# Two channel norms of a vision tower: centred values from TensorE in four PSUM banks instead of a VectorE subtraction

## The chip, the cores and the metric
One core of a Trainium2 chip runs the whole program. The metric is the device time of one execution in microseconds; the kernel before took 907.34 us (median of three).

## What is computed
A small vision tower: patch embedding, two window-attention blocks with their multilayer perceptrons, a linear state-space mixer, and a mixture of experts. The activations have 64 channels and 2 x 2 x 3137 tokens. The change touches the two last layer norms: the one ahead of the experts, without gain, and the one behind them, with gain and bias and a residual.

```python
def _layernorm(x, axis=-1, eps=1e-05):
    m = jnp.mean(x, axis=axis, keepdims=True)
    v = jnp.var(x, axis=axis, keepdims=True)
    return (x - m) / jnp.sqrt(v + eps)
...
def _layer_norm(x, gamma, beta):                       # inside the experts' part
    mu = jnp.mean(x, axis=-1, keepdims=True)
    var = jnp.var(x, axis=-1, keepdims=True)
    return (x - mu) * jax.lax.rsqrt(var + LN_EPS) * gamma + beta
...
h = h + _L0_attn_ref(_layernorm(h, axis=-1), ...)      # the mixer
h = h + _L0_ffn_ref(_layernorm(h, axis=-1), ...)       # the experts; in it x is the normed h
# its last line: out = _layer_norm(out + x, gamma, beta)
```

## The kernel before
Activations lie with channels on partitions: two groups of 64 channels make 128 partitions, and 6274 columns hold the tokens. The tail of the kernel works through the columns in 14 chunks of 448 (`CH`) and a last one of 2 columns (the class tokens), `NCH + 1` = 15 in all. A mean over channels is a mean over partitions, so TensorE does it: a product with `mean_ones` (1/64 in each group's square of 128 x 128) puts the mean of each token on all its partitions. A constant `centre` (the identity less `mean_ones`) is in the same table; the mixer uses it. A float32 product appears in the profile as two matmul passes with a weight load each.

Every stage is an `nc.Block()` with one function per engine. The order on each engine is the order of the code, and semaphores are set by hand. Nothing is scheduled automatically. `tail` (L1578) runs the mixer, then `channel_norm` as `cn1` on `H1` (the tile `X`), the router, the experts, and `channel_norm` as `cn2` on `Y` (the tile `f_cols`), whose results are stored.

In `channel_norm`, step k does this on each engine; `q` is k mod 4:

- TensorE: the mean product of chunk k into one of two banks `ps_mean` (L956), then the product of the squares of chunk k-1 into one of two banks `ps_var` (L962).
- VectorE: `centred` = chunk less mean (L1007), then `finish` of chunk k-2.
- ScalarE: `Square` of `centred` (L983), then of chunk k-1 `Ln` of the variance (L989) and `Exp` of minus half of that (L992), which is the reciprocal root `rstd`. `Square`, `Ln` and `Exp` are in one table set, loaded once at the start.

`finish` is `ffn_in` in the first norm: a multiply into `X3` (tile `spare`, L1600) and the sum of the chunk before for the router (L1604). In the second norm it is `final`: `scaled = centred * gamma * rstd` (L1617), then `res = scaled + beta + H1` (L1620). SyncE stores each `res` (L1623). `done` counts finished chunks. A trace merges `cn1` and `cn2` and leaves out buffer numbers, as in `cn_centred`.

The mixer has a norm of its own with the same three activations, `mix_sq`, `mix_lnv`, `mix_rstd` (L1203, L1241, L1244). Its `Square` and its multiply (L1270) read the centred values in PSUM.

Of the kernel before, what the change touches and what calls it, by code (L numbers as in the profile page):

```python
# [10 lines left out]
ALU = mybir.AluOpType  # L11
ACT = mybir.ActivationFunctionType
AX = mybir.AxisListType
ds = bass.ds
# [58 lines left out]
def wait(eng, sem, value):  # L73

    if isinstance(value, int) and value <= 0:
        return
    eng.wait_ge(sem, value)  # L77
# [823 lines left out]
def extent(k):  # L901

    return (CLS, 2) if isinstance(k, int) and k == NCH else (k * CH, CH)
# [11 lines left out]
            clear_spent(nc)  # L915


def channel_norm(nc, name, src, con, finish, product=None, after_product=None, on_pool=None, out_dma=None, setup=None):

# [1 line left out]
    with ExitStack() as ctx:  # L923
        sb = lambda nm, shape, dt=F32: ctx.enter_context(nc.sbuf_tensor(f"{name}_{nm}", shape, dt))
        pb = lambda nm, shape, dt=F32: ctx.enter_context(nc.psum_tensor(f"{name}_{nm}", shape, dt))
        sem = lambda nm: ctx.enter_context(nc.semaphore(f"{name}_{nm}"))
        centred = [sb(f"centred{i}", [P, CH]) for i in range(4)]
        square = [sb(f"square{i}", [P, CH]) for i in range(4)]
        lnv = [sb(f"lnv{i}", [P, CH]) for i in range(2)]
        rstd = [sb(f"rstd{i}", [P, CH]) for i in range(4)]  # L930
        eps = sb("eps", [P, 1])
        ps_mean = [pb(f"ps_mean{i}", [P, 512]) for i in range(2)]
        ps_var = [pb(f"ps_var{i}", [P, 512]) for i in range(2)]
        ps_x = [pb(f"ps_x{i}", [P, 512]) for i in range(2)]
        eps_set = sem("eps_set")
        mean_ps = sem("mean_ps")
        centred_ready = sem("centred_ready")
        square_ready = sem("square_ready")
        var_ps = sem("var_ps")
        ln_ready = sem("ln_ready")  # L940
        rstd_ready = sem("rstd_ready")
        done = sem("done")
        extra_ps = sem("extra_ps")
        extra_done = sem("extra_done")
        inner = sem("inner")
        stored = [sem(f"stored{i}") for i in range(4)]
        ones = con("mean_ones")
        is_live = lambda k: live(k, NCH + 1)
        with nc.Block() as block:
            @block.tensor  # L950
            def _(pe):
                def step(k, q):
                    if is_live(k):
                        at, n = extent(k)
                        wait(pe, centred_ready, k - 1)
                        nc.tensor.matmul(ps_mean[q % 2][:, 0:n], ones, src[:, ds(at, n)], start=True, stop=True).then_inc(mean_ps, 1)  # L956
                    if is_live(k - 1):
                        at, n = extent(k - 1)
                        v = (q - 1) % 4
                        pe.wait_ge(square_ready, k)  # L960
                        wait(pe, ln_ready, k - 2)
                        nc.tensor.matmul(ps_var[v % 2][:, 0:n], ones, square[v][:, 0:n], start=True, stop=True).then_inc(var_ps, 1)  # L962
                    if product is not None and is_live(k - 3):
                        at, n = extent(k - 3)
                        pe.wait_ge(done, k - 2)
                        wait(pe, extra_done, k - 4)
                        product(at, n, ps_x[(q - 3) % 2]).then_inc(extra_ps, 1)

                chunks(pe, step, NCH + (1 if product is None else 3))

            @block.scalar
            def _(act):

                nc.scalar.add_instruction(mybir.InstLoadActFuncSet(name=nc.get_next_instruction_name(), engine=mybir.EngineType.Activation,
                                                                   act_func_set_id=LN_EXP_SET, ins=[], outs=[]))
                act.wait_ge(eps_set, 1)

                def step(k, q):
                    if is_live(k):
                        at, n = extent(k)  # L980
                        act.wait_ge(centred_ready, k + 1)
                        wait(act, var_ps, k - 3)
                        nc.scalar.activation(square[q][:, 0:n], centred[q][:, 0:n], ACT.Square).then_inc(square_ready, 1)  # L983
                    if is_live(k - 1):
                        at, n = extent(k - 1)
                        v = (q - 1) % 4
                        act.wait_ge(var_ps, k)
                        wait(act, rstd_ready, k - 2)
                        nc.scalar.activation(lnv[v % 2][:, 0:n], ps_var[v % 2][:, 0:n], ACT.Ln, bias=eps[:]).then_inc(ln_ready, 1)  # L989
                        act.wait_ge(ln_ready, k)  # L990
                        wait(act, done, k - 4)
                        nc.scalar.activation(rstd[v][:, 0:n], lnv[v % 2][:, 0:n], ACT.Exp, scale=-0.5).then_inc(rstd_ready, 1)  # L992

                chunks(act, step, NCH + 1)

            @block.vector
            def _(dve):
                nc.vector.memset(eps[:], EPS).then_inc(eps_set, 1)
                if setup is not None:
                    setup(dve)  # L1000

                def step(k, q):
                    if is_live(k):
                        at, n = extent(k)
                        dve.wait_ge(mean_ps, k + 1)
                        wait(dve, done, k - 3)
                        nc.vector.tensor_tensor(centred[q][:, 0:n], src[:, ds(at, n)], ps_mean[q % 2][:, 0:n], ALU.subtract).then_inc(centred_ready, 1)  # L1007
                    if is_live(k - 2):
                        at, n = extent(k - 2)
                        v = (q - 2) % 4  # L1010
                        dve.wait_ge(rstd_ready, k - 1)
                        finish(dve, k - 2, v, at, n, centred[v], rstd[v], done, inner, stored)
                    if after_product is not None and is_live(k - 4):
                        at, n = extent(k - 4)
                        dve.wait_ge(extra_ps, k - 3)
                        after_product(at, n, ps_x[q % 2]).then_inc(extra_done, 1)

                chunks(dve, step, NCH + (2 if product is None else 4))

            if on_pool is not None:  # L1020
                @block.gpsimd
                def _(pool):
                    def step(k, q):
                        pool.wait_ge(done, k + 1)
                        on_pool(*extent(k))
                    chunks(pool, step, NCH)

            if out_dma is not None:
                @block.sync
                def _(sp):  # L1030
                    def step(k, q):
                        sp.wait_ge(done, k + 1)
                        out_dma(sp, q, *extent(k)).then_inc(stored[q], 16)
                    chunks(sp, step, NCH)
                    for q in range(4):
                        sp.wait_ge(stored[q], 16 * ((NCH + 4 - q) // 4))
# [698 lines left out]
```

## Time and profile before

| | |
|---|---|
| runs | 907.31, 907.34, 908.63 us, median 907.34 |
| the profiled execution | 905.31 us, of which the traced span is 903.4 |
| busy, share of the span | TensorE 90%, VectorE 68%, ScalarE 76%, GpSimd 56% |
| first norm (`cn1`) | from 770.6 to 800.4 us |
| experts | up to 869.1 us |
| second norm (`cn2`) | from 869.4 to the end of the span |

Times in the trace are microseconds from the start of the span. A row of a timeline gives start, duration, engine, line, operation, what is written and what is read, and behind it in brackets how long the engine had stood idle and what released it. PE is TensorE's matmul, DVE is VectorE, ACT is ScalarE, SPq is SyncE's queue. Starts on one engine can be closer together than a duration: the next instruction begins before the last has left the pipeline. So the pace of an engine is read from starts. The granted clock is given as a share of full rate, 1.00 for 2.4 GHz and 0.50 for 1.2 GHz.

### The profile page before, as it was taken

The page shows a single profiled execution, that of the slowest core. Times are in us where ns is not written, and L with a number is a line of the kernel's source. Part 1 is how long each engine was busy: PE and PEld are TensorE (multiplying, and loading weights), DVE is VectorE, ACT ScalarE, POOL GpSimd, SP SyncE. Part 2 cuts the span into 40 slices and gives each one's busy share as a digit, 9 for nine tenths or more (in the row PEclk, how much of TensorE's full clock was granted, in tenths as well). Part 3 has the DMA queues.
Part 4 walks back from the last instruction along what each step waited for, and adds up shares of the span by engine and source line. Part 5 has one row for each costly group of instructions (what it writes and reads, how often), then busy time and mean ns, then how long its engine had stood idle before and what let it go on. Part 6 is the DMA issues. An engine that isn't in the chain of part 4 may idle for free. (4 is left out here: it accounts for less than half of the span.)

```text
span 903.4 us, 26898 instructions
## 1 busy us (share of the span) xinstructions
PE 810.8 (90%) x10538; PEld 477.6 (53%) x10538; DVE 618.6 (68%) x1392; ACT 683.9 (76%) x1326; POOL 505.0 (56%) x577
## 2 busy tenths in 40 slices
PE   6789999999999799699999999997998698838996
PEld 2257666666666433477667776764333244323342
DVE  3648888888878311488887888885125998778348
ACT  4568889888887766688888889877666767745667
POOL 5068887887887100598788878972742758000000
PEclk9999999999999799799999999998999989867999
DMA  3000000000000000000000000000100000000003
GB/s 107 1 2 3 3 3 3 3 3 4 3 3 3 1 1 1 2 3 4 2 4 2 4 3 3 3 3 3 57 0 2 0 1 0 0 0 1 1 21 123
DMA packets 4068, 8.61 MB, mean 10 GB/s; under 512 B 834, under 2 KB 3112, under 8 KB 3944
## 3 DMA queue, kind: packets, MB, share of 16 engines
q1 hardware_dynamic: 3944, 6.90, 2.3%
q8 instruction: 85, 1.39, 0.6%
q14 instruction: 39, 0.32, 0.1%
HBM read 3.68 MB, written 3.21 MB: 8 GB/s over the span
## 5 line engine op out<-in xcount | busy, mean ns | idle before, releaser
L753 POOL TENSOR_TENSOR at_prob<-at_prob,at_mx 98x784 f32<-98x784 f32 x128 | 192.3, 1502 | 89.4 <-DVE at_mx L665 89.2
L660 DVE TENSOR_TENSOR at_prob<-at_ps_s,table 98x784 f32<-98x784 f32 x128 | 124.7, 975 | 83.0 <-PE at_ps_s L457 82.0
L575 ACT ACTIVATE at_prob<-at_prob 98x784 f32<-98x784 f32 x128 | 109.3, 854 | 25.6 <-POOL at_prob L753 22.2
L457 PE MATMUL at_ps_s<-k_bd,q_bd 64*98 64x196 f32 x1024 | 118.9, 351 | 8.3 <-DVE X L700 3.1
L665 DVE TENSOR_REDUCE at_mx<-at_prob 98x16 f32<-98x784 f32 x128 | 122.7, 958 | 0.1
L580 ACT ACTIVATE at_probT<-at_ps_t 98x784 f32<-98x784 f32 x128 | 105.2, 822 | 15.6 <-PE at_ps_t L486 14.6
L486 PE MATMUL at_ps_t<-common,at_prob 98*98 98x98 f32 x1024 | 113.2, 254 | 0.0
L731 POOL TENSOR_TENSOR k_bd<-at_k_sb,common 128x392 f32<-128x392 f32 x128 | 109.0, 851 | 0.0
L457 PEld LDWEIGHTS at_ps_s<-k_bd,q_bd 64*98 64x98 f32 x1024 | 77.0, 164 | 37.3 <-issue 25.9
L486 PEld LDWEIGHTS at_ps_t<-common,at_prob 98*98 98x98 f32 x1024 | 87.7, 128 | 15.3
L737 POOL TENSOR_SCALAR X<-X,folded_pb 128x392 f32<-128x392 f32 (+2 forms) x34 | 40.9, 1207 | 90.1 <-PE at_ps_t L521 90.1
L475 PE MATMUL at_ps_v<-folded_v,at_xn 128*98 128x128 f32 x512 | 87.8, 295 | 0.0
L869 ACT ACTIVATE ml_hid<-ml_ps_h,folded_b 128x448 f32<-128x448 f32 x112 | 62.0, 634 | 30.9 <-PE ml_ps_h L843 30.8
L497 PE MATMUL at_ps_o<-at_probT,v_bd 98*32 98x49 f32 x4096 | 71.1, 209 | 6.7 <-ACT at_probT L580 2.8
L497 PEld LDWEIGHTS at_ps_o<-at_probT,v_bd 98*32 98x32 f32 x4096 | 53.5, 109 | 42.6 <-ACT at_probT L580 25.2
L475 PEld LDWEIGHTS at_ps_v<-folded_v,at_xn 128*98 128x98 f32 x512 | 60.4, 166 | 24.8 <-issue 20.9
L879 DVE SCALAR_TENSOR_TENSOR X<-ml_ps_y,block_w,X 128x448 f32<-128x448 f32 x28 | 17.9, 679 | 80.0 <-PE ml_ps_y L853 80.0
L730 POOL TENSOR_TENSOR q_bd<-at_q_sb,common 128x196 f32<-128x196 f32 x128 | 65.9, 515 | 4.7 <-ACT at_k_sb L611 4.7
L843 PE MATMUL ml_ps_h<-spare,folded_w 64*128 64x448 f32 x224 | 54.3, 605 | 4.4 <-PEq L447 4.4
L584 ACT ACTIVATE at_lden<-at_den 128x196 f32<-128x196 f32 x128 | 46.4, 362 | 14.6 <-DVE at_den L649 13.4
L467 PE MATMUL at_ps_s<-at_oT,block_w 128*64 128x98 f32 x512 | 50.1, 272 | 4.0 <-DVE at_oT L654 2.9
L671 DVE TENSOR_TENSOR v_bd<-at_ps_v,common 98x256 f32<-98x256 f32 x128 | 53.5, 418 | 0.2 <-issue 0.2
(212 smaller groups left out, 1472.3 us busy)
## 6 DMA issues: line engine op xcount, KB each, us to landing
out<-res SPq DMA_DIRECT2D x14, 224.0 KB, 2.0
block_w<-in_blocks SPq DMA_DIRECT2D x2, 485.5 KB, 4.4
pat<-in_patches SPq DMA_DIRECT2D x12, 56.0 KB, 2.8
ew<-in_ew SPq DMA_DIRECT2D x1, 512.0 KB, 4.2
tail_w<-in_tail_w SPq DMA_DIRECT2D x1, 475.5 KB, 3.1
table<-in_biases SPq DMA_DIRECT2D x2, 150.1 KB
ew<-in_ew SPq DMA_DIRECT2D x1, 256.0 KB, 4.3
common<-in_common SPq DMA_DIRECT2D x1, 204.0 KB, 3.0
```

What stands on the lines that cost most here:

```text
L457: last = nc.tensor.matmul(ps_s[0:PAIR, h, f * QH * TOK:(f + 1) * QH * TOK], q_bd[s % 2][r, f, :, :].rearrange("p i q -> p (i q)"), k_bd[s ...
L475: last = nc.tensor.matmul(ps_v[0:PAIR, i * P:(i + 1) * P], xn[r % 2][:, i, c, :, :].rearrange("p a t -> p (a t)"), fold.v[:], start=True, ...
L486: last = nc.tensor.transpose(ps_t[0:PAIR, x // 4, x % 4 * PAIR:(x % 4 + 1) * PAIR], pairs[:, x, :], con("ident")[0:PAIR, 0:PAIR])
L497: last = nc.tensor.matmul(ps_o[at:at + 32, x * TOK:(x + 1) * TOK], v_bd[s % 2][:, 4 * x + 2 * h + j, :, :].rearrange("p z e -> p (z e)"), ...
L575: nc.scalar.activation(e, e, ACT.Exp).then_inc(exp_ready, 1)
L580: nc.scalar.activation(probT[s % 2][:].rearrange("p (h x) q -> p h (x q)", h=2), ps_t[0:PAIR, :, 0:4 * PAIR], ACT.Copy).then_inc(t_ready, 1)
L660: nc.vector.tensor_tensor(prob[s % 2][:], ps_s[0:PAIR, :, SCORES].rearrange("p h (f x) -> p h f x", f=2), own, ALU.add).then_inc(biased, 1)
L665: nc.vector.reduce_max(mx[s % 2][:], prob[s % 2][:].rearrange("p h f (j k) -> p (h f j) k", k=TOK), AX.X).then_inc(max_ready, 1)
L730: nc.gpsimd.tensor_tensor(q_bd[s % 2][:], q_sb[r % 2][:, :, c, :].unsqueeze(2).to_broadcast([P, 2, 2, TOK]), own_image, ALU.mult).then_inc ...
L731: nc.gpsimd.tensor_tensor(k_bd[s % 2][:], k_sb[r % 2][:, :, c, :].unsqueeze(2).to_broadcast([P, 2, QH, TOK]), own_head, ALU.mult).then_inc ...
L753: nc.gpsimd.tensor_tensor(scored, scored, mx[s % 2][:].unsqueeze(2).to_broadcast([PAIR, 2 * NH, TOK]), ALU.subtract).then_inc(shifted, 1)
L869: nc.scalar.activation(hid[u % 2][j][:], ps_h[j][:, 0:CH], ACT.Gelu, bias=fold.b1[:, u % 2:u % 2 + 1]).then_inc(h_ready, 1)
```

## The change
In both norms TensorE multiplies the chunk by `centre` instead of `mean_ones`, so that PSUM holds the centred values themselves, and VectorE's subtraction goes. `Square` and the finishing operation read them in PSUM. They have to stay there until the chunk is finished, so four banks (`ps_c`) take the place of two (`ps_mean`); six of eight banks are in use. The centring product of chunk k waits until chunk k-4 is finished (`done`). Unused parts of the function (`product`, `after_product`, `on_pool`, `setup`) go as well, and `square_ready` becomes two semaphores, used in turn.

```diff
-        centred = [sb(f"centred{i}", [P, CH]) for i in range(4)]
...
-        ps_mean = [pb(f"ps_mean{i}", [P, 512]) for i in range(2)]
+        ps_c = [pb(f"ps_c{i}", [P, 512]) for i in range(4)]
         ps_var = [pb(f"ps_var{i}", [P, 512]) for i in range(2)]
-        ps_x = [pb(f"ps_x{i}", [P, 512]) for i in range(2)]
...
             def _(pe):
                 def step(k, q):
                     if is_live(k):
                         at, n = extent(k)
-                        wait(pe, centred_ready, k - 1)
-                        nc.tensor.matmul(ps_mean[q % 2][:, 0:n], ones, src[:, ds(at, n)], start=True, stop=True).then_inc(mean_ps, 1)
+                        wait(pe, done, k - 3)
+                        nc.tensor.matmul(ps_c[q][:, 0:n], con("centre"), src[:, ds(at, n)], start=True, stop=True).then_inc(cen_ps, 1)
                     if is_live(k - 1):
                         at, n = extent(k - 1)
                         v = (q - 1) % 4
-                        pe.wait_ge(square_ready, k)
+                        pe.wait_ge(square_ready[v % 2], (k - 1) // 2 + 1)
                         wait(pe, ln_ready, k - 2)
-                        nc.tensor.matmul(ps_var[v % 2][:, 0:n], ones, square[v][:, 0:n], start=True, stop=True).then_inc(var_ps, 1)
...
+                        nc.tensor.matmul(ps_var[v % 2][:, 0:n], con("mean_ones"), square[v][:, 0:n], start=True, stop=True).then_inc(var_ps, 1)
...
                 def step(k, q):
                     if is_live(k):
                         at, n = extent(k)
-                        act.wait_ge(centred_ready, k + 1)
+                        act.wait_ge(cen_ps, k + 1)
                         wait(act, var_ps, k - 3)
-                        nc.scalar.activation(square[q][:, 0:n], centred[q][:, 0:n], ACT.Square).then_inc(square_ready, 1)
+                        nc.scalar.activation(square[q][:, 0:n], ps_c[q][:, 0:n], ACT.Square).then_inc(square_ready[q % 2], 1)
...
                 def step(k, q):
-                    if is_live(k):
-                        at, n = extent(k)
-                        dve.wait_ge(mean_ps, k + 1)
-                        wait(dve, done, k - 3)
-                        nc.vector.tensor_tensor(centred[q][:, 0:n], src[:, ds(at, n)], ps_mean[q % 2][:, 0:n], ALU.subtract).then_inc(centred_ready, 1)
                     if is_live(k - 2):
                         at, n = extent(k - 2)
                         v = (q - 2) % 4
                         dve.wait_ge(rstd_ready, k - 1)
-                        finish(dve, k - 2, v, at, n, centred[v], rstd[v], done, inner, stored)
+                        finish(dve, k - 2, v, at, n, ps_c[v], rstd[v], done, inner, stored)
```

TensorE in the steady part of the first norm, with the semaphores it waits for in brackets. Before:

```order
L956 MATMUL cn_ps_mean<-X,common 128x448 [waits cn1_centred_ready]
L962 MATMUL cn_ps_var<-cn_square,common 128x448 [waits cn1_ln_ready,cn1_square_ready]
L956 MATMUL cn_ps_mean<-X,common 128x448 [waits cn1_centred_ready]
L962 MATMUL cn_ps_var<-cn_square,common 128x448 [waits cn1_ln_ready,cn1_square_ready]
L956 MATMUL cn_ps_mean<-X,common 128x448 [waits cn1_centred_ready]
```

The same place of the changed kernel, where lines are about 10 lower:

```order
L950 MATMUL cn_ps_c<-X,common 128x448 [waits cn1_done]
L956 MATMUL cn_ps_var<-cn_square,common 128x448 [waits cn1_ln_ready,cn1_square_ready1]
L950 MATMUL cn_ps_c<-X,common 128x448 [waits cn1_done]
L956 MATMUL cn_ps_var<-cn_square,common 128x448 [waits cn1_ln_ready,cn1_square_ready0]
L950 MATMUL cn_ps_c<-X,common 128x448 [waits cn1_done]
```

The order of the two products is the same; the first of each pair waits for a finished chunk instead of a subtraction.

VectorE in the steady part of the second norm, with buffer numbers. Before:

```order
L1617 SCALAR_TENSOR_TENSOR scaled0<-cn2_centred2,tail_w,cn2_rstd2 128x448
L1620 SCALAR_TENSOR_TENSOR res2<-scaled0,tail_w,X 128x448
L1007 TENSOR_TENSOR cn2_centred1<-f_cols,cn2_ps_mean1 128x448
L1617 SCALAR_TENSOR_TENSOR scaled1<-cn2_centred3,tail_w,cn2_rstd3 128x448
L1620 SCALAR_TENSOR_TENSOR res3<-scaled1,tail_w,X 128x448
L1007 TENSOR_TENSOR cn2_centred2<-f_cols,cn2_ps_mean0 128x448
```

And the changed kernel:

```order
L1587 SCALAR_TENSOR_TENSOR scaled1<-cn2_ps_c3,tail_w,cn2_rstd3 128x448
L1590 SCALAR_TENSOR_TENSOR res3<-scaled1,tail_w,X 128x448
L1587 SCALAR_TENSOR_TENSOR scaled0<-cn2_ps_c0,tail_w,cn2_rstd0 128x448
L1590 SCALAR_TENSOR_TENSOR res0<-scaled0,tail_w,X 128x448
L1587 SCALAR_TENSOR_TENSOR scaled1<-cn2_ps_c1,tail_w,cn2_rstd1 128x448
L1590 SCALAR_TENSOR_TENSOR res1<-scaled1,tail_w,X 128x448
```

Two operations a chunk are left of three, and the first reads one of the four banks.

## Rows read from the trace of the kernel before

**Rows 1.** The page's chain that ended last, share of the span by line.

```profile
DVE scaled L1617 1%; DVE cn_centred L1007 1%; PE cn_ps_mean L956 0%; DVE res L1620 0%; PE cn_ps_var L962 0%; ACT cn_lnv L989 0%; ACT cn_rstd L992 0%; DVEq L1619 0%; ACT cn_square L983 0%; ACTq L77 0%
```

**Rows 2.** Timeline of one steady chunk of the second norm.

```profile
888.40 0.58 ACT L983 ACTIVATE cn_square<-cn_centred 128x448 f32<-128x448 f32 x1 [0.21 <-DVE cn_centred L1007]
...
889.67 0.61 DVE L1007 TENSOR_TENSOR cn_centred<-f_cols,cn_ps_mean 128x448 f32<-128x448 f32 x1
889.89 0.92 PE L956 MATMUL cn_ps_mean<-f_cols,common 128*128 128x448 f32 x2
...
890.21 0.68 DVE L1617 SCALAR_TENSOR_TENSOR scaled<-cn_centred,tail_w,cn_rstd 128x448 f32<-128x448 f32 x1
890.32 0.58 ACT L983 ACTIVATE cn_square<-cn_centred 128x448 f32<-128x448 f32 x1 [0.21 <-DVE cn_centred L1007]
...
890.99 0.68 DVE L1620 SCALAR_TENSOR_TENSOR res<-scaled,tail_w,X 128x448 f32<-128x448 f32 x1
```

**Rows 3.** Timeline of the first norm: Squares of chunks 2, 6 to 8, and 13.

```profile
776.76 0.58 ACT L983 ACTIVATE cn_square<-cn_centred 128x448 f32<-128x448 f32 x1 [0.16 <-DVE cn_centred L1007]
...
783.67 0.58 ACT L983 ACTIVATE cn_square<-cn_centred 128x448 f32<-128x448 f32 x1 [0.15 <-DVE cn_centred L1007]
...
785.29 0.56 ACT L983 ACTIVATE cn_square<-cn_centred 128x448 f32<-128x448 f32 x1
...
787.13 0.58 ACT L983 ACTIVATE cn_square<-cn_centred 128x448 f32<-128x448 f32 x1 [0.15 <-DVE cn_centred L1007]
...
795.65 0.56 ACT L983 ACTIVATE cn_square<-cn_centred 128x448 f32<-128x448 f32 x1
```

**Rows 4.** Timeline of the mixer: ScalarE's three activations without idle time.

```profile
689.18 0.58 ACT L1244 ACTIVATE mix_rstd<-mix_lnv 128x448 f32<-128x448 f32 x1
689.66 0.53 ACT L1203 ACTIVATE mix_sq<-mix_ps_c 128x448 f32<-128x448 f32 x1
690.08 0.63 ACT L1241 ACTIVATE mix_lnv<-mix_ps_n,mix_eps 128x448 f32<-128x448 f32 x1
690.74 0.58 ACT L1244 ACTIVATE mix_rstd<-mix_lnv 128x448 f32<-128x448 f32 x1
```

**Rows 5.** Groups by line and shape, whole span: busy us, mean ns, idle before.

```profile
L983 ACT ACTIVATE cn_square<-cn_centred 128x448 f32<-128x448 f32 x28 | 16.0, 573 | 6.7 <-DVE cn_centred L1007 6.3
L1600 DVE TENSOR_TENSOR spare<-cn_centred,cn_rstd 128x448 f32<-128x448 f32 x14 | 8.7, 623 | 1.6 <-ACT cn_rstd L992 1.5
L1270 DVE TENSOR_TENSOR spare<-mix_ps_c,mix_rstd 128x448 f32<-128x448 f32 x14 | 8.4, 604 | 2.2 <-ACT mix_rstd L1244 2.2
L1203 ACT ACTIVATE mix_sq<-mix_ps_c 128x448 f32<-128x448 f32 x14 | 7.5, 536 | 2.7 <-PE mix_ps_c L1144 2.6
```

**Rows 6.** Timeline: starts of both norms, and the second's chunk 13.

```profile
770.64 3.32 PE L956 MATMUL cn_ps_mean<-X,common 128*128 128x448 f32 x4 [6.43 <-PEq L1138]
...
773.85 1.47 PE L962 MATMUL cn_ps_var<-cn_square,common 128*128 128x448 f32 x2
...
776.02 0.58 ACT L992 ACTIVATE cn_rstd<-cn_lnv 128x448 f32<-128x448 f32 x1
...
874.39 0.58 ACT L992 ACTIVATE cn_rstd<-cn_lnv 128x448 f32<-128x448 f32 x1
...
875.24 0.58 ACT L983 ACTIVATE cn_square<-cn_centred 128x448 f32<-128x448 f32 x1 [0.27 <-DVE cn_centred L1007]
...
896.07 0.58 ACT L983 ACTIVATE cn_square<-cn_centred 128x448 f32<-128x448 f32 x1 [0.21 <-DVE cn_centred L1007]
```

**Rows 7.** Timeline: VectorE at the end of the second norm.

```profile
897.81 0.68 DVE L1617 SCALAR_TENSOR_TENSOR scaled<-cn_centred,tail_w,cn_rstd 128x448 f32<-128x448 f32 x1 [0.33 <-ACT cn_rstd L992]
...
900.90 0.22 DVE L1620 SCALAR_TENSOR_TENSOR res<-scaled,tail_w,X 128x2 f32<-128x2 f32 x1
```

**Rows 8.** Stretches of the first norm: busy us (count) by engine, granted clock, DMA.

```profile
778.00:796.00 18.00, 17.36 (x44) 7.02 (x42) 16.84 (x32) 16.92 (x32) 0.00 (x0) 1.00 0.00 0
772.00:773.00 1.00, 1.00 (x2) 0.33 (x1) 0.50 (x1) 0.00 (x0) 0.00 (x0) 0.50 0.00 0
```

More of the change, by code:

```diff
@@ L915, in _, with channel_norm @@
             clear_spent(nc)
-def channel_norm(nc, name, src, con, finish, product=None, after_product=None, on_pool=None, out_dma=None, setup=None):
+def channel_norm(nc, name, src, con, finish, out_dma=None):
     with ExitStack() as ctx:
@@ L931, in channel_norm @@
         eps = sb("eps", [P, 1])
-        ps_mean = [pb(f"ps_mean{i}", [P, 512]) for i in range(2)]
+        ps_c = [pb(f"ps_c{i}", [P, 512]) for i in range(4)]
         ps_var = [pb(f"ps_var{i}", [P, 512]) for i in range(2)]
-        ps_x = [pb(f"ps_x{i}", [P, 512]) for i in range(2)]
         eps_set = sem("eps_set")
-        mean_ps = sem("mean_ps")
-        centred_ready = sem("centred_ready")
-        square_ready = sem("square_ready")
+        cen_ps = sem("cen_ps")
+        square_ready = [sem(f"square_ready{i}") for i in range(2)]
         var_ps = sem("var_ps")
@@ L942, in channel_norm @@
         done = sem("done")
-        extra_ps = sem("extra_ps")
-        extra_done = sem("extra_done")
         inner = sem("inner")
         stored = [sem(f"stored{i}") for i in range(4)]
-        ones = con("mean_ones")
         is_live = lambda k: live(k, NCH + 1)
@@ L959, in step @@
                         v = (q - 1) % 4
-                        pe.wait_ge(square_ready, k)
+                        pe.wait_ge(square_ready[v % 2], (k - 1) // 2 + 1)
                         wait(pe, ln_ready, k - 2)
-                        nc.tensor.matmul(ps_var[v % 2][:, 0:n], ones, square[v][:, 0:n], start=True, stop=True).then_inc(var_ps, 1)
[L963 to L969, printed above, removed]
+                        nc.tensor.matmul(ps_var[v % 2][:, 0:n], con("mean_ones"), square[v][:, 0:n], start=True, stop=True).then_inc(var_ps, 1)
+                chunks(pe, step, NCH + 1)
             @block.scalar
@@ L998, in _ @@
                 nc.vector.memset(eps[:], EPS).then_inc(eps_set, 1)
-                if setup is not None:
-                    setup(dve)
                 def step(k, q):
-                    if is_live(k):
-                        at, n = extent(k)
-                        dve.wait_ge(mean_ps, k + 1)
-                        wait(dve, done, k - 3)
-                        nc.vector.tensor_tensor(centred[q][:, 0:n], src[:, ds(at, n)], ps_mean[q % 2][:, 0:n], ALU.subtract).then_inc(centred_ready, 1)
                     if is_live(k - 2):
@@ L1011, in step @@
                         dve.wait_ge(rstd_ready, k - 1)
-                        finish(dve, k - 2, v, at, n, centred[v], rstd[v], done, inner, stored)
[L1013 to L1026, printed above, removed]
+                        finish(dve, k - 2, v, at, n, ps_c[v], rstd[v], done, inner, stored)
+                chunks(dve, step, NCH + 2)
             if out_dma is not None:
```

## The prediction
> **What bounds the kernel now.** I read the page first, then the two stretches that the diff touches, 770.6 to 800.4 us (first norm) and 869.4 to 903.4 us (second norm), by timeline. Everything else in the kernel keeps its instructions and their order, so only these 64 us can move. The page's chain of waits [rows 1] covers only the last stretch; it lists the second norm's work, and the VectorE lines lead it: the scaling at L1617 and the subtraction at L1007.
>
> The timeline of one steady chunk of the second norm [rows 2] shows why. ScalarE's Square starts at 888.40 and the next at 890.32, a period of 1.92 us. VectorE fills that: subtraction at 889.67, scaling 0.54 later, result 0.78 after that, and the remaining 0.60 until the next subtraction. ScalarE's Square waits until the subtraction has ended (889.67 + 0.61 = 890.28; the Square starts at 890.32). The row's bracket names the subtraction as what released it. So VectorE sets the pace there. In the first norm [rows 3] the Squares come at 783.67, 785.29 and 787.13: 1.62 and 1.84 us in turn. Over its eleven steady steps it goes from 776.76 to 795.65, which is 18.89 us or 1.72 each. There VectorE and ScalarE take turns as the limit: in the 1.62 steps ScalarE is nearly full, in the 1.84 steps it stands behind the subtraction.
>
> **What the change removes and what then limits.** It removes 15 subtractions per norm, 0.61 us each [rows 2], from VectorE. TensorE's matmul count is unchanged: the centring matrix takes the place of the averaging matrix, same shape. ScalarE keeps three activations a chunk, but its Square reads PSUM. VectorE's finishing operation reads PSUM instead of SBUF.
>
> The new pace is ScalarE's if nothing else is slower. The mixer, earlier in this kernel, runs exactly that triple with its Square read from PSUM, and at one place without idling [rows 4]: Square to Ln 0.42, Ln to Exp 0.66, Exp to the Square before it 0.48 (689.18 to 689.66). The sum is 1.56 us a chunk. The other end of the bound is the best step of the first norm with its Square from SBUF, 1.62 [rows 3]. I take 1.56, since the operands are the mixer's. The Square from PSUM is also the shorter one as an instruction, 536 against 573 ns [rows 5].
>
> VectorE then needs 0.78 + 0.60 = 1.38 us a chunk in the second norm [rows 2], and at most 0.62 for the multiply [rows 5] and as much for the sum in the first, 1.24. Both fit below 1.56. TensorE needs two products a chunk. Each shows 0.92 us in the timeline [rows 2], but such rows overlap. At half clock the first two products take 3.32 us together, 1.66 each with all start-up counted in, and the first variance product 1.47 [rows 6]. At full clock that is 0.74 to 0.83 a product, 1.48 to 1.66 a chunk. Against 1.56 this is close, so I looked at its order: the centring of chunk k+1 is issued before the variance of chunk k, and so runs during ScalarE's work on other chunks. TensorE falls behind only as far as it stops waiting, and then its weight loads are hidden.
>
> **The new wait.** Each centring product now waits until the finishing of four chunks earlier has freed its bank, and the variance product of the chunk before is queued behind it; ScalarE's Ln waits for that. In the first norm the multiply frees the bank early. In the second the bank counts as free only after both VectorE steps. Take the Square of chunk k at time T. Exp of k-1 ends at T + 0.42 + 0.66 + 0.58 = T + 1.66; its scaling starts at T + 1.69, its result at T + 2.47 and ends at T + 3.15. Chunk k-3 is two periods earlier: T + 0.03. Centring k+1 starts there, with 0.92 is ready near T + 1.0, and the Square wants it at T + 1.56. The variance of k follows at about T + 0.85 and ends near T + 1.77; Ln of k wants it at T + 1.98. So 0.2 us of slack is left. I count the new wait at nothing, with 0 to 0.2 us a chunk as its bounds.
>
> **First norm.** The start is TensorE's: two centring products at half clock occupy it from 770.64 to 773.96 [rows 6], and the first variance product was started at 773.85 anyway. So the earlier Square (it need not wait for a subtraction) gains almost nothing there; up to 0.2 us, of which I count 0.05. The first Exp stays at 776.02; the third Square then follows it 0.48 later at 776.50 instead of 776.76 [rows 3, 6]: 0.26. Eleven steps of 1.72 become 1.56: 18.89 - 17.16 = 1.73. The last operations follow in the same pattern. Sum 2.0 us.
>
> **Second norm.** The first Exp stays at 874.39, so the third Square comes at 874.87 instead of 875.24: 0.37. From there to the fourteenth at 896.07 [rows 6] it is 20.83 us; 11 x 1.56 = 17.16 leaves 3.67. The end is a string on VectorE that begins when the thirteenth Exp ends, from the scaling at 897.81 to the last result at 900.90 [rows 7]. It has no subtraction in it and moves as a whole. Then the last store goes out as before. Sum 4.0, with 0.05 from the earlier start again.
>
> Together 6.0 + 0.1 = **6.1 us**. The profiled execution took 905.31, which becomes 899.2. The median of the runs is 907.34, 2.0 above it; the same gain gives **901.2 us**, 0.68% less.
>
> **A rule against the change.** VectorE's multiply with one PSUM operand takes 604 ns in the mixer, with both in SBUF 623 ns here [rows 5]. So I count no cost for VectorE's new operand. The Trainium skill, "VectorE: DVE Perf Modes", section "The TRN2 errata — SBUF-src ops pay a fixed extra latency per instruction", has it the other way: 120 cycles of fixed cost for a PSUM source on VectorE against 58 from SBUF, at 0.96 GHz an estimate of 65 ns more each. By that rule three finishings in each norm's last string would cost 0.4 us in all and the time would be 901.6; this case's rows disagree. For ScalarE the same table gives a PSUM source the smaller cost (172 against 224 cycles), and there the rows agree (536 against 573 ns).
>
> **Rivals.**
> (A) The four banks turn too slowly in the second norm: the slack of 0.2 is eaten by the waits' own delays and the fact that matmul ends are modelled. For it: TensorE is nearly full (1.48 to 1.66 in 1.56), and the centring has no work behind which it could hide if it comes late. Against it: the slack is positive at each step of the count above. Price: 0.1 to 0.2 us in 11 steps, 1.1 to 2.2 us; 902.3 to 903.4, middle 902.8.
> (B) ScalarE's pace stays at 1.62 in both norms, as in the best steps of [rows 3]. 22 steps x 0.06 = 1.3 us: 902.5.
> (C) The chain starts earlier than counted. The first variance product begins right behind the centring ones, and both norms gain the full 0.2: 0.3 us more, 900.9; with a pace of 1.53 another 0.7, 900.2.
> (D) Slower than before: TensorE's clock. In the first norm it is granted half of its rate while TensorE works its first 4 us, after a stretch in which it stood idle, and full rate from 778 to 796 [rows 6, 8]. If the new pattern of waits on the finishing made TensorE lose the full rate in the steady part, each chunk would cost its two products at half clock, 3.0 to 3.3 us (1.66 each from [rows 6]), some 1.5 to 1.7 above my 1.56. The gain is gone after 4 such chunks and the kernel slower by more than 0.2% from 5 or 6 on; eight would give 907.34 - 6.1 + 8 x 1.6 = 914.0. For it: the low rate does occur at the norm's start. Against it: TensorE was already full-rate with longer pauses than the new order leaves.
> That the change does not do what it says can be left out: in the built order the subtractions are gone from VectorE and nothing takes their place.
>
> **How the numbers follow.** Forecast (paces near 1.56 in both norms, with C as its lower edge) 0.66; A 0.15; B 0.12; something that leaves no difference, such as D for some three to five chunks, 0.03; D in full 0.04. A measurement of this kernel can tell about 0.2%, 1.8 us, from no change; 905.5 is that border, and the forecast, A and B are all below it. So faster 0.93, same 0.03, slower 0.04. Range: 900.0 (C with the quicker pace) to 903.4 (A at its dear end).
>
> **What would show it.** Square to Square 1.56 in both norms, in the second as in the first; ScalarE's idle time before Square and Ln near zero after the third chunk; VectorE waiting for the Exp in every chunk; the finishing at the same 0.62 and 0.68 us. A shows as Ln waiting for the variance product, and TensorE waiting for the result of L1590; B as 0.48 from Square to Ln; D as a granted clock below 1.00 in the steady parts. The prediction is wrong if the steady period is above 1.65 in either norm, or if a stretch outside the two norms moves by more than the runs scatter.

## The result and the profile after

The changed kernel took 901.98 us (median of 12 runs, 896.44 to 903.96) against 907.76 for the kernel before in the same series (median of 12, 907.06 to 911.63). The ratio is 0.9929, with a 95% interval of 0.9914 to 0.9944: 0.7% faster, clear of no change. The forecast was 901.2.

The page's chain that ended last, [rows 1] before, has changed its leader. The VectorE subtraction is gone and ScalarE stands first:

```profile
ACT 1%; issue 1%; PE 1%; DVE 0%; ACTq 0%; DVEq 0%
ACT cn_lnv L978 1%; ACT cn_square L972 0%; PE cn_ps_c L950 0%; PE cn_ps_var L956 0%; DVE res L1590 0%; DVE scaled L1587 0%; ACT cn_rstd L981 0%; ACTq L77 0%; DVEq L1589 0%
```

The timeline of two steady chunks of the first norm, ScalarE alone, answers to [rows 3]:

```profile
783.50 0.58 ACT L981 ACTIVATE cn_rstd<-cn_lnv 128x448 f32<-128x448 f32 x1
783.98 0.53 ACT L972 ACTIVATE cn_square<-cn_ps_c 128x448 f32<-128x448 f32 x1
784.40 0.63 ACT L978 ACTIVATE cn_lnv<-cn_ps_var,cn_eps 128x448 f32<-128x448 f32 x1
785.06 0.58 ACT L981 ACTIVATE cn_rstd<-cn_lnv 128x448 f32<-128x448 f32 x1
785.54 0.53 ACT L972 ACTIVATE cn_square<-cn_ps_c 128x448 f32<-128x448 f32 x1
```

The starts lie 0.48, 0.42, 0.66 and 0.48 apart, the mixer's pattern of [rows 4] to the hundredth, and no row carries a bracket: nothing is waited for. Square to Square is 1.56. The steps no longer alternate between 1.62 and 1.84.

The timeline of the second norm, where [rows 2] stood:

```profile
888.79 0.68 DVE L1590 SCALAR_TENSOR_TENSOR res<-scaled,tail_w,X 128x448 f32<-128x448 f32 x1
...
889.44 0.52 ACT L972 ACTIVATE cn_square<-cn_ps_c 128x448 f32<-128x448 f32 x1
889.52 0.30 PEld L950 LDWEIGHTS cn_ps_c<-f_cols,common 128*128 128x128 f32 x2 [0.51 <-DVE res L1590]
889.56 0.69 DVE L1587 SCALAR_TENSOR_TENSOR scaled<-cn_ps_c,tail_w,cn_rstd 128x448 f32<-128x448 f32 x1
889.57 0.97 PE L950 MATMUL cn_ps_c<-f_cols,common 128*128 128x448 f32 x2
889.86 0.63 ACT L978 ACTIVATE cn_lnv<-cn_ps_var,cn_eps 128x448 f32<-128x448 f32 x1
...
890.35 0.69 DVE L1590 SCALAR_TENSOR_TENSOR res<-scaled,tail_w,X 128x448 f32<-128x448 f32 x1
890.38 0.92 PE L956 MATMUL cn_ps_var<-cn_square,common 128*128 128x448 f32 x2
...
891.00 0.53 ACT L972 ACTIVATE cn_square<-cn_ps_c 128x448 f32<-128x448 f32 x1
```

Here too the Squares are 1.56 apart. The result of 888.79 ends at 889.47, and only then does TensorE load the weights for the next centring product (889.52). The new wait is there in each chunk, as counted (T + 0.03 for a Square at T = 889.44). It costs nothing, because ScalarE is still busy: Ln and Square start without a wait. The margin is small: the variance product of the last chunk shown starts at 890.38 and ends at 891.30, and Ln wants it at 891.42 (0.42 behind the Square). The waits of the steady part of the second norm say the same; no row has ScalarE as the one that waits:

```profile
DVE scaled L1587 <- ACT cn_rstd L981: 6.0, 5, 5.2
PEld cn_ps_c L950 <- DVE res L1590: 5.4, 11, 0.6
PEld cn_ps_var L956 <- ACT cn_square L972: 2.3, 11, 0.3
```

The groups by shape, which answer to [rows 5], give 528 ns for Square with its operand in PSUM (573 before, 536 in the mixer) and 625 for the first norm's multiply (623 before):

```profile
L972 ACT ACTIVATE cn_square<-cn_ps_c 128x448 f32<-128x448 f32 x28 | 14.8, 528 | 2.5 <-PE cn_ps_c L950 2.5
L1587 DVE SCALAR_TENSOR_TENSOR scaled<-cn_ps_c,tail_w,cn_rstd 128x448 f32<-128x448 f32 x14 | 9.6, 683 | 6.7 <-ACT cn_rstd L981 6.0
L1570 DVE TENSOR_TENSOR spare<-cn_ps_c,cn_rstd 128x448 f32<-128x448 f32 x14 | 8.8, 625 | 12.3 <-ACT cn_rstd L981 12.2
```

The two profiled spans, 903.4 and 899.8 us, differ by 3.6 us and not by 5.8. From the first instruction of each stage:

| stage | before | after | difference |
|---|---|---|---|
| up to the mixer | 683.3 | 682.2 | -1.1 |
| mixer | 87.4 | 90.5 | +3.1 |
| first norm | 29.8 | 28.6 | -1.2 |
| router and experts | 69.0 | 68.8 | -0.2 |
| second norm | 34.0 | 29.8 | -4.2 |

The mixer's code is the same in both. The difference goes with TensorE's granted clock near the mixer's start. The same stretch of both traces, before first (columns as in [rows 8]):

```profile
684.00:692.00 8.00, 7.73 (x24) 3.79 (x22) 3.15 (x7) 7.00 (x15) 1.33 (x2) 1.00 0.01 4
```

```profile
684.00:692.00 8.00, 8.00 (x17) 4.20 (x17) 1.98 (x5) 4.22 (x10) 1.32 (x2) 0.62 0.00 1
```

At a mean of 0.62 the matmul records there are 17 instead of 24. Of the 13 profiled executions of this study, two (the kernel before and the six-bank variant below) have the 87.4 us mixer and eleven have one of 90.1 to 90.6, whatever was changed. So the profile that I predicted from was an execution 3 us better than usual in a stretch the change does not touch, which is very likely also why it lay 2.0 us below the median. From here on I compare norms by their own length and period, and whole kernels by the timed runs.

### The profile page after: what moved, and what is told of

Its sections match the earlier page's. It is cut to its first block and busy times, and to the rows that moved or that the text cites. A ratio compares the mean times of both kernels' runs of the same rounds, so it can differ in the third digit from the quotient of the medians.

```text
span 899.8 us, 26846 instructions
## 1 busy us (share of the span) xinstructions
PE 809.2 (90%) x10538; PEld 479.1 (53%) x10538; DVE 605.0 (67%) x1362; ACT 681.5 (76%) x1326; POOL 504.4 (56%) x577
```

## The experiments

The length of a norm is from its first centring (or mean) product to the last operation of the norm, in the second norm to the end of the span. The period is the mean from the sixth Square to the last full one. The clock is what TensorE was granted at the norm's start. In the first norm "half for" counts from its first product. In the second norm the clock is still full at the first product; where it then falls to half, the time it stays there is given. Each ratio is to runs of the kernel before in the same series, and the series ran at different times and on different chips. So kernels of different series are compared by their ratios.

| kernel | first norm: period, length, start clock | second norm: period, length, start clock | ratio to before, interval |
|---|---|---|---|
| before | 1.73, 29.8, half for 4.1 us | 1.91, 34.0, half for 3.4 us | |
| changed | 1.57, 28.6, half for 6.1 us | 1.57, 29.8, half for 3.4 us | 0.9929 (0.9914 to 0.9944) |
| first norm only | 1.56, 28.6, half for 6.1 us | 1.91, 33.9, half for 3.4 us | 0.9977 (0.9961 to 0.9994) |
| second norm only | 1.73, 29.3, half for 2.8 us | 1.57, 28.5, full | 0.9944 (0.9924 to 0.9965) |
| subtraction back, unused | 1.57, 28.6, half for 6.0 us | 1.92 from the ninth Square, 33.4, half for 3.4 us | 0.9987 (0.9971 to 1.0004) |
| three banks | 1.88, 31.8, half for 5.4 us | 2.31, 38.5, half for 3.4 us | 1.0071 (1.0043 to 1.0100) |
| six banks | 1.57, 27.7, half for 4.2 us | 1.57, 28.5, full | 0.9917 (0.9882 to 0.9952) |
| bfloat16 squares | 1.57, 27.2, half for 6.1 us | 1.57, 27.9, full | 0.9889 (0.9870 to 0.9909) |
| Ln two back | 1.50, 28.0, half for 6.1 us | 1.50, 29.5, half for 3.4 us | 0.9895 (0.9867 to 0.9923) |
| extra products | 1.57, 26.0, full | 1.57, 28.5, full | 0.9889 (0.9873 to 0.9906) |
| before, extra products | 1.73, 28.5, full | 1.91, 33.9, half for 3.4 us | 0.9990 (0.9974 to 1.0006) |
| extra products, Ln two back | 1.50, 25.3, full | 1.50, 29.5, half for 3.4 us | 0.9897 (0.9870 to 0.9925) |
| the same, bfloat16 squares | 1.41, 23.9, full | 1.41, 26.7, full | 0.9863 (0.9840 to 0.9887) |

**Each norm alone.** The kernel before with the new function added beside the old one, and one call turned to it. The first:

```diff
-    channel_norm(nc, "cn1", H1, con, ffn_in)
+    channel_norm_c(nc, "cn1", H1, con, ffn_in)
```

> Only the first norm takes centred values from TensorE; the second stays as it was. Theory (VectorE's subtraction set part of the pace, ScalarE sets it now): Square to Square 1.56 in the first norm instead of 1.72, the norm 1.2 to 2.0 us shorter, depending on how long TensorE stays at half clock at its start; the second norm unchanged at a 1.92 period. Total 1 to 2 us below the kernel before. Rival (the two norms' gains are not their own, but come from placement or scatter): the total falls by much more or not at all, with the steady period unchanged.

906.4 us against 908.42, ratio 0.9977. The first norm took 28.6 us with a period of 1.56; the second kept 1.91.

The second:

```diff
-    channel_norm(nc, "cn2", Y, con, final, out_dma=store)
+    channel_norm_c(nc, "cn2", Y, con, final, out_dma=store)
```

> Only the second norm takes centred values from TensorE. Theory: its period falls from 1.92 to 1.56, the norm from 34.0 to 29.9 us; the first norm keeps 1.72. Total 4 us below the kernel before, so that the two halves add up to the whole (about 5.8). Rival: as for the first norm alone.

903.4 against 908.42, ratio 0.9944, 3.2 to 6.9 us. The period fell from 1.91 to 1.57. The two ratios together give 0.992, the whole's 0.9929 within the intervals. So the gain is made of the two norms' own gains, with the second the larger.

**Load or chain.** The changed kernel, with a subtraction of the same size back on VectorE that nobody uses:

```diff
                 def step(k, q):
+                    if is_live(k):
+                        at, n = extent(k)
+                        dve.wait_ge(cen_ps, k + 1)
+                        nc.vector.tensor_tensor(unused[q][:, 0:n], src[:, ds(at, n)], src[:, ds(at, n)], ALU.subtract)
```

> The changed kernel with a subtraction of the same size back on VectorE in each step of both norms, its result used by nobody (operands both in SBUF). It separates VectorE's load from the place of the subtraction in the chain. Load theory (in the second norm three VectorE operations filled the 1.92 us): the second norm goes back to about 1.92 a chunk, the total up by some 4 us; in the first norm three operations need about 1.6, so it stays at 1.60 to 1.62. Chain theory (what cost time was that Square waited for the subtraction): both norms stay at 1.56 and the time stays at that of the changed kernel.

906.79 us. The ratio is 0.9987 against the changed kernel's 0.9929, some 5 us more. VectorE's timeline in the second norm:

```profile
885.55 0.69 DVE L1595 SCALAR_TENSOR_TENSOR res<-scaled,tail_w,X 128x448 f32<-128x448 f32 x1
886.15 0.62 DVE L994 TENSOR_TENSOR cn_unused<-f_cols 128x448 f32<-128x448 f32 x1
886.69 0.68 DVE L1592 SCALAR_TENSOR_TENSOR scaled<-cn_ps_c,tail_w,cn_rstd 128x448 f32<-128x448 f32 x1
887.47 0.68 DVE L1595 SCALAR_TENSOR_TENSOR res<-scaled,tail_w,X 128x448 f32<-128x448 f32 x1
```

0.60, 0.54 and 0.78, the 1.92 of [rows 2] again, though ScalarE's Square no longer waits for the subtraction. The norm's fourth to sixth Square were still 1.57 apart; the period rose from there to 1.92 at the ninth. VectorE falling behind until the four banks hold the others back would do that; no run tests it. In the second norm the load theory holds and the chain theory falls. In the first norm the period stayed at 1.57: three VectorE operations fit beside ScalarE there. So, by elimination, what the first norm had lost before was the wait of Square behind the subtraction, every other step. I had put 1.60 to 1.62 there, a little too much.

**Banks: three and six.** The three-bank variant:

```diff
-        ps_c = [pb(f"ps_c{i}", [P, 512]) for i in range(4)]
+        ps_c = [pb(f"ps_c{i}", [P, 512]) for i in range(3)]
...
-                        wait(pe, done, k - 3)
-                        nc.tensor.matmul(ps_c[q][:, 0:n], con("centre"), src[:, ds(at, n)], start=True, stop=True).then_inc(cen_ps, 1)
+                        wait(pe, done, k - 2)
+                        nc.tensor.matmul(ps_c[k % 3][:, 0:n], con("centre"), src[:, ds(at, n)], start=True, stop=True).then_inc(cen_ps, 1)
```

> The changed kernel with three banks for the centred values instead of four: centring of chunk k waits for the finishing of chunk k-3. By the count from the prediction the loop finishing of k-2, centring of k+1, variance of k, Ln, Exp, both VectorE steps is 4.6 us long in the second norm; spread over two chunks that gives 2.3 a chunk, over three (four banks) 1.53, just under ScalarE's 1.56. In the first norm, with one VectorE step, about 3.7 and so 1.87. So three banks: second norm near 2.3, first near 1.87 a chunk, the total some 13 us above the changed kernel and above the kernel before. Rival (banks play no part, since the new wait is always over in time): 1.56 in both norms.

914.99 us, 0.7% slower than the kernel before, and by the ratios some 13 us above the changed kernel. The periods were 2.31 and 1.88 against 2.3 and 1.87 expected. The waits of the second norm, most of it, show the loop that closes: TensorE waits for the result step, ScalarE for the centring product.

```profile
PEld cn_ps_c L950 <- DVE res L1590: 14.5, 11, 2.0
DVE scaled L1587 <- ACT cn_rstd L981: 13.6, 8, 5.4
PE cn_ps_c L950 <- DVE res L1590: 7.6, 6, 1.3
ACT cn_square L972 <- PE cn_ps_c L950: 5.1, 5, 1.1
```

The six-bank variant is the same edit with 6 and a wait for `done` at k - 5.

> The changed kernel with six banks for the centred values instead of four (eight of eight in use). Theory: four are just enough (1.53 by the bank loop against ScalarE's 1.56), so nothing moves: 1.56 to 1.57 a chunk in both norms, the same time as the changed kernel within the scatter. Rival (the wait for the bank costs a little in the second norm, where the trace shows TensorE waiting for the result step 11 times): the second norm gets shorter than 29.8 us.

903.3 us (897.21 to 904.44), ratio 0.9917. The period stayed at 1.57 in both norms. Its norms are shorter than the changed kernel's in the trace (27.7 and 28.5), but the whole difference lies before the fourth Square, where the granted clock differed (below). From there on they keep the same pace. Four banks with a full clock at the second norm's start (the rows "second norm only" and "extra products" of the table) also take 28.5. Four banks are the least that do, and more bring nothing at ScalarE's pace.

**Is it ScalarE or TensorE that sets 1.56?** The two were close in the prediction (1.56 against 1.48 to 1.66), so each was relieved alone. First TensorE, with squares and averaging matrix in bfloat16 (this changes the rounding of the variance):

```diff
-        square = [sb(f"square{i}", [P, CH]) for i in range(4)]
+        square = [sb(f"square{i}", [P, CH], BF16) for i in range(4)]
+        ones16 = sb("ones16", [P, P], BF16)
...
-                        nc.tensor.matmul(ps_var[v % 2][:, 0:n], con("mean_ones"), square[v][:, 0:n], start=True, stop=True).then_inc(var_ps, 1)
+                        nc.tensor.matmul(ps_var[v % 2][:, 0:n], ones16[:], square[v][:, 0:n], start=True, stop=True).then_inc(var_ps, 1)
```

> The changed kernel with the squares written as bfloat16 and averaged with a bfloat16 copy of the averaging matrix, which takes TensorE one short pass in place of two long ones (less than 0.4 us instead of 0.75). ScalarE theory: the steady 1.56 stays in both norms though TensorE has half as much to do there; only the starts, where TensorE works at half clock, get shorter by about 1 us each. TensorE theory: the steady period falls to about 1.2 to 1.4. The copy of the averaging matrix adds about 0.2 us on VectorE at the start of each norm, beside the first centring product. The variance is rounded in its squares to 8 bits.

899.59 us, ratio 0.9889. The steady period is 1.57 in both norms though the variance product now takes one pass:

```profile
787.42 0.36 PE L960 MATMUL cn_ps_var<-cn_square,cn_ones 128*128 128x448 bf16 x1 [0.32 <-ACT cn_square L976]
787.50 0.61 DVE L1579 TENSOR_REDUCE sums<-spare 128x1 f32<-128x448 f32 x1
787.64 0.30 PEld L952 LDWEIGHTS cn_ps_c<-X,common 128*128 128x128 f32 x2
787.64 1.02 PE L952 MATMUL cn_ps_c<-X,common 128*128 128x448 f32 x2
787.92 0.58 ACT L985 ACTIVATE cn_rstd<-cn_lnv 128x448 f32<-128x448 f32 x1
788.40 0.53 ACT L976 ACTIVATE cn_square<-cn_ps_c 128x448 bf16<-128x448 f32 x1
```

TensorE now waits 0.32 for the Square in each chunk. So it did not set 1.56. The gain of this variant is in the starts, where TensorE's products are what ScalarE waits for: the third Square of the first norm comes 5.2 us after the first product instead of 6.3, at the same 6.1 us of half clock. Most of the second norm's 1.9 us (27.9 against 29.8) is the clock, which stayed full there in this profile; against 28.5 of float32 squares at full clock 0.6 are left.

Then ScalarE: with six banks, step k does Ln of chunk k-2, Square of k, Exp of k-2.

```diff
+                    if is_live(k - 2):
+                        n = extent(k - 2)[1]
+                        act.wait_ge(var_ps, k - 1)
+                        wait(act, rstd_ready, k - 3)
+                        nc.scalar.activation(lnv[v % 2][:, 0:n], ps_var[v % 2][:, 0:n], ACT.Ln, bias=eps[:]).then_inc(ln_ready, 1)
                     if is_live(k):
...
-                    if is_live(k - 1):
...
+                    if is_live(k - 2):
+                        n = extent(k - 2)[1]
+                        act.wait_ge(ln_ready, k - 1)
+                        wait(act, done, k - 5)
+                        nc.scalar.activation(rstd[v][:, 0:n], lnv[v % 2][:, 0:n], ACT.Exp, scale=-0.5).then_inc(rstd_ready, 1)
```

> Six banks, and ScalarE takes Ln and Exp of the chunk two back, in the order Ln, Square, Exp, so that Exp no longer stands directly behind the Ln it needs (0.66 us from start to start). ScalarE theory (it sets 1.56): its pace becomes about 0.48 + 0.42 + 0.48 = 1.38, and then TensorE is next with two products at 0.75 each, 1.50 a chunk in both norms; 0.06 less in some 24 steps, about 1.5 us less than the changed kernel, with two more steps of latency at the ends giving part of it back. Rival (TensorE sets 1.56 already): the period stays at 1.56 or grows.

900.04 us, ratio 0.9895. The period is 1.50 in both norms, as expected of TensorE's two products at 0.75. ScalarE's timeline:

```profile
784.27 0.63 ACT L973 ACTIVATE cn_lnv<-cn_ps_var,cn_eps 128x448 f32<-128x448 f32 x1
784.87 0.54 ACT L978 ACTIVATE cn_square<-cn_ps_c 128x448 f32<-128x448 f32 x1
785.31 0.57 ACT L983 ACTIVATE cn_rstd<-cn_lnv 128x448 f32<-128x448 f32 x1
785.78 0.63 ACT L973 ACTIVATE cn_lnv<-cn_ps_var,cn_eps 128x448 f32<-128x448 f32 x1
```

Relieving ScalarE moved the period, and relieving TensorE alone did not. In the changed kernel ScalarE sets the pace, with TensorE 0.06 us behind it.

**The starts.** The changed kernel with eight products at the end of the mixer, where TensorE stands idle:

```diff
                 for j in rest:
                     product(j)
+                pe.wait_ge(ln_ready, UNITS)
+                for _ in range(8):
+                    nc.tensor.matmul(ps_n[0][:, 0:CH], con("mean_ones"), u_cols[:, 0:CH], start=True, stop=True)
```

> The changed kernel with eight float32 products of 448 columns added on TensorE at the mixer's end, where it stands idle for 6.7 us ahead of the first norm; nobody uses their result. Theory (the first norm's start is slow because TensorE comes out of that idle time at half clock): the granted clock is 1.00 from the norm's first product, the third Square comes about 3.9 us after the first product instead of 6.3, and the norm takes 26.2 us instead of 28.6; total 2.4 us less, or less than that where the added products make the mixer end later. Rival (the low clock at the start does not come from the idle time): the start stays as it is and the time the same.

899.13 us, ratio 0.9889. The granted clock is 1.00 from the norm's first product. A stretch of the changed kernel's first norm, and under it the same place here:

```profile
772.60:778.60 6.00, 5.97 (x8) 2.80 (x9) 0.06 (x1) 3.44 (x5) 0.00 (x0) 0.50 0.00 0
```

```profile
773.60:777.00 3.40, 3.29 (x8) 1.48 (x9) 0.05 (x1) 2.80 (x4) 0.00 (x0) 1.00 0.00 0
```

The norm took 26.0 us instead of 28.6, close to the 26.2 expected, and the third Square came 4.1 us after the first product instead of 6.3. So the low clock at the first norm's start does come from the idle time ahead. It costs 2.6 us where it lasts 6.1 us, and 1.7 where it lasts 4.2 (27.7, six banks). The ratios, 0.9889 against 0.9929, put the whole kernel's gain at 3.6 us, more than the 2.4 expected, with an uncertainty of 1.5 us on each.

The kernel before with the same eight products:

> The kernel before with the eight extra products at the mixer's end. With the granted clock at 1.00 from the first norm's start in both, this kernel against the changed one with the same products compares the two norms without the start's noise. Theory: 1.72 and 1.91 a chunk as in the kernel before; first norm about 27.5 to 28 us, against 26.0 with the change. Total 0.5 to 2 us below the kernel before, since the start is shorter here too, and about 6 to 7 us above the changed kernel with the same products (899.1). Rival (the products bring something of their own to the changed kernel alone): this one does not get faster.

906.98 us against 907.5, ratio 0.9990. The interval (0.9974 to 1.0006) includes no change, and also most of the 0.5 to 2 us expected. In the traces its first norm is 28.5 us, where 27.5 to 28 was expected, and 2.5 above the 26.0 of the changed kernel with the same start. A direct comparison at an equal start is therefore 2.5 us for the first norm. The second norms of these two are not comparable: in one the clock fell to half and in the other it did not. By the ratios (0.9990 and 0.9889) the two kernels are 1.0% apart, 9 us with an uncertainty of 2, where 6 to 7 was expected. The two profiles account for 7.9 us of it: 2.5 in the first norm and 5.4 in the second, of which some 1.3 is the clock. The 1.3 us between that and the ratios lie within the uncertainty.

**Two combinations.** The extra products with the Ln two chunks back:

> The changed kernel with six banks, Ln and Exp two chunks back (Ln, Square, Exp), and the eight extra products ahead of the first norm. All in float32. Theory: TensorE's 1.50 a chunk in both norms and a first norm that starts at full clock, the first norm 25.5 us, so 1 to 1.5 us below the changed kernel with the extra products alone (899.1), near 898. Rival (the added latency of two more steps eats the gain): 899.

898.95 us, ratio 0.9897. The first norm took 25.3 us, near the 25.5 expected, and the periods are 1.50. The runs do not tell it from the extra products alone (0.9889): their intervals overlap almost wholly.

The same with bfloat16 squares:

> The same with the squares in bfloat16, so that TensorE is relieved as well. Theory: with 1.56 and then 1.50 gone, ScalarE's pipelined pace of 0.48 + 0.42 + 0.48 = 1.38 sets the period in both norms, and in the second VectorE's two steps need the same 1.38; 0.12 less in some 24 steps than in float32, about 3 us: near 895. Rival (TensorE's floor was something else than its two products, or VectorE needs more than 1.38 with both operands waiting): 1.45 or more in the second norm.

895.5 us, ratio 0.9863 (0.9840 to 0.9887), the best of the study. The period is 1.41 in both norms, for 1.38 expected. ScalarE's timeline in the second norm shows it full:

```profile
880.50 0.74 ACT L977 ACTIVATE cn_lnv<-cn_ps_var,cn_eps 128x448 f32<-128x448 f32 x1
...
881.01 0.66 ACT L982 ACTIVATE cn_square<-cn_ps_c 128x448 bf16<-128x448 f32 x1
881.44 0.70 ACT L987 ACTIVATE cn_rstd<-cn_lnv 128x448 f32<-128x448 f32 x1
...
881.90 0.76 ACT L977 ACTIVATE cn_lnv<-cn_ps_var,cn_eps 128x448 f32<-128x448 f32 x1
```

0.51, 0.43 and 0.46. Each row is longer than in the changed kernel (0.74 for Ln against 0.63), yet the starts are closer together. A longer row does not mean a slower engine here. My reading, which no run tests, is that it contains time behind the instruction ahead. The first norm has the same 1.41, and there VectorE has less to do than in the second, so the limit is ScalarE in both.

## Why the prediction was right

Point by point, by the prediction's own steps.

- **VectorE sets the pace of the second norm.** Shown by the unused subtraction, which brought 1.92 back without the old dependence.
- **The new pace is the mixer's 1.56.** Measured 1.565 in both norms, with the three distances of [rows 4]. The other end of the bound, 1.62 (rival B), fell, and so did B's sign: Square to Ln is 0.42 and not 0.48.
- **TensorE at 1.48 to 1.66, hidden.** It is 1.50, shown where ScalarE was relieved.
- **The new wait costs nothing, with 0.2 us of slack.** The count of the loop was right in its size: from the same terms I had 2.3 and 1.87 us for three banks, and 2.31 and 1.88 came. It gives 1.53 for four, which is under ScalarE's 1.56 by only 0.03 a chunk. The trace's slack is 0.12 us and not 0.2: the variance product starts at T + 0.94 where I had T + 0.85. Rival A was near, and did not happen. Half of its sign did show, TensorE waiting for the result of L1590 in eleven chunks; the other half, Ln waiting for the variance product, did not. So that first half alone is no sign of a loss.
- **No cost for VectorE's PSUM operand.** 625 against 623 ns, and 683 against 680 for the scaling. The Trainium skill's figures in "VectorE: DVE Perf Modes" ("The TRN2 errata — SBUF-src ops pay a fixed extra latency per instruction") would put an estimated 65 ns more on each; this trace does not show it. For ScalarE they would take an estimated 43 ns off, and 45 ns went (573 to 528).
- **Second norm 4.0 us, with 0.05 more.** Measured 4.2 in the two profiles, in both of which the clock fell to half 0.9 us after the first product. The terms are less exact than their sum. The third Square came 5.15 us after the first product where I had 5.37, so rival C's earlier start did come there. The eleven steps behind it gave 3.45 instead of 3.67, since the first of them still took 1.73. The end gave 0.1 where I had nothing. That the two misses cancel is luck.
- **First norm 2.0 us, with 0.05 more.** This term was mis-sized for the pair of profiles, which show 1.2. The step that failed is "the first Exp stays at 776.02": TensorE's clock stayed at half for 6.1 us from the start and not for 4.1, so that Exp came 5.52 after the start instead of 5.38, and the third Square 6.32 instead of 5.86, the fourth at 8.22 instead of 7.42. Where the clock came up after about 4 us as in the trace before, the gain is 2.1, as computed; that profile is the six-bank variant's (27.7 us against 29.8). Whether the change itself had a part in the longer stay at half clock is not shown (last section). With a full-clock start on both sides it is 2.5.
- **The total.** 6.1 forecast. The ratio gives 6.4 us of 907.76, with an interval of 5.1 to 7.8; the two norms in the pair of profiles give 5.4. (The range's lower edge was set at 900.0, but rival C's own sum is 900.2; nothing hangs on it.)
- **"Only these 64 us can move."** The prediction was to be wrong if a stretch outside the norms moved by more than the runs scatter. The mixer moved by 3.1 us between the two profiles, within the 4.6 us over which the twelve runs of the kernel before spread, and the six-bank variant, which has the change, has the 87.4 us of the kernel before. So it is not the change's doing. But the sentence was too strong: a profile compared as a whole would have shown 3.6 us and hidden 1.8 of the 5.4.

Rival D, the clock, did touch the kernel, but at the starts only, and it did so before the change too. In the steady parts it was 1.00, as this stretch of the changed kernel's second norm shows:

```profile
875.00:893.00 18.00, 18.00 (x48) 7.90 (x47) 15.37 (x23) 17.59 (x36) 0.00 (x0) 1.00 0.34 129
```

## What to carry to other kernels

When an operation leaves the busiest engine, work out the next limit from starts at a place where another stage already runs the same instructions without idling; it was right to 0.01 us here. Count the loop that a buffer closes (from its release through every engine back to it) and divide by the chunks it may span: that says how many buffers are enough, and one fewer can cost more than the change brings. And compare stages, not spans, between two profiles: a stage nobody touched moved by 3 us, half of what was looked for.

## What the hardware showed that I had not expected

How long TensorE stays at half clock at the same place is not the same from one execution to the next. In the first norm, counted from its first product, it stood at 0.50 for 2.8 us (second norm only), 4.1 (before) and 6.1 (changed), each after 6.4 to 6.7 us of idle time. The two profiles with the old first norm have the shortest stays. The seven with the new one that began at half have 4.2 to 6.1, five of them 6.0 or 6.1. The six-bank variant shows that the new norm can have a short one too; whether it has long ones more often is not shown. The six-bank variant, for the 4.0 us after its start:

```profile
770.00:774.00 4.00, 4.00 (x6) 1.90 (x7) 0.06 (x1) 2.33 (x3) 0.00 (x0) 0.50 0.00 0
```

The second norm has only 0.6 us of idle time ahead and begins at full clock. In eight of the 13 profiles the clock then fell to half, 0.9 us after the first product in five of them (in the others between the first product and 1.3 us behind it), and stayed there for 3.4 us, though TensorE was working. The changed kernel, whose second norm begins at 870.04:

```profile
870.00:871.00 1.00, 0.96 (x3) 0.62 (x4) 0.06 (x1) 1.00 (x1) 0.00 (x0) 0.96 0.00 0
871.00:874.00 3.00, 3.00 (x6) 1.32 (x5) 0.00 (x0) 1.37 (x3) 0.00 (x0) 0.50 0.00 0
```

In the other five it kept the full clock, as with only the second norm changed:

```profile
872.00:876.00 4.00, 3.86 (x10) 1.87 (x11) 0.06 (x1) 3.37 (x5) 0.00 (x0) 1.00 0.00 0
```

That makes 1.3 us of the norm's length (28.5 against 29.8). In all three profiles with the old second norm the clock fell, and in five of the ten with the new one. Whether the change shifts these odds was not tried and stays open; it needs many profiles of the same two kernels. The timed runs scatter with the clock: of the changed kernel's twelve, the two fastest (896.44 and 900.12 us) have the highest mean granted clock, 0.963 and 0.955 against 0.949 to 0.953 in the others. Which starts those runs owed it to their records do not show.
